# Layer normalisations moved from VectorE to ScalarE, a shorter quantisation and maxima split, and shifted slots in an attention-plus-FFN block

## The diff under test

Five edits. (1) The twelve scaled and shifted 128x128 pieces of an ending's three normalisations go from VectorE, which took `(x - mean) * rstd`, to ScalarE, which takes `rstd * x + shift`; GpSimd makes `shift = -mean * rstd` in two further small operations per normalisation. (2) The marking of values past 448 takes two VectorE steps in place of four: one scaling by 3.4e38 / 470, then by 0, and the addition. (3) The split of the maxima drops its negation; the three extra rows of the keys hold -1 in place of 1. (4) The transposition of the maxima is put one step later, and the copies behind it too. (5) The pieces of the ending stand in other slots, most of them about four steps sooner.

```diff
-        MAXIMA_AT = (0, 1)
-        PE_C, DVE_C, POOL_C, ACT_C = 4, 47, 10, 5
-        NORMED_AT, OUTPUT_AT, QUANTIZED_AT, FFN_AT = (3, 2), (6, 1), (13, 3), (14, 1)
+        MAXIMA_AT = (0, 2)
+        PE_C, DVE_C, POOL_C, ACT_C = 4, 33, 16, 17
+        NORMED_AT, OUTPUT_AT, QUANTIZED_AT, FFN_AT = (3, 2), (5, 3), (12, 3), (13, 1)
...
# TensorE, step()
-                    if (t, i) == (1, 0) and G in PIECES_AT:
+                    if (t, i) == ((2, 0) if c == 3 else (1, 0)) and G in PIECES_AT:
+                        if c == 3 and not first:
+                            pe.wait_ge(c_act, ACT_C * (b - 1) + 13)
                         project(*PIECES_AT[G], mt_copied, G + 1)
...
# ScalarE, ending()
+                def normalize(dst, x, tiles, at, ready):
+                    hold(act, c_pool, POOL_C * b + ready)
+                    for t in tiles:
+                        nc.scalar.activation(dst[:, t, :], x[:, t, :], ACT.Identity, scale=rstd[:, t:t + 1],
+                                             bias=shift[:, t:t + 1]).then_inc(c_act, 1)
+                for n, (first_half, second_half) in enumerate((((7, 2), (7, 3)), ((10, 2), (10, 3)), ((15, 2), (15, 3)))):
+                    dst, x, at, ready = ((x1, x1, 1, 6), (x2, x1, 5, 12), (x1, x2, 13, 16))[n]
+                    if (slot, j) == first_half:
+                        normalize(dst, x, (0, 1), at, ready)
+                    if (slot, j) == second_half:
+                        normalize(dst, x, (2, 3), at, ready)
...
# GpSimd, split_maxima()
-                pool.tensor_scalar(mneg[:, :], m, -1.0, None, ALU.mult).then_inc(msplit, 1)
+                pool.tensor_copy(mpart(0), m).then_inc(msplit, 1)
                 hold(pool, msplit, x(1))
-                pool.tensor_copy(mpart(0), mneg[:, :]).then_inc(msplit, 1)
+                tt(mleft[:, :], m, mpart(0), ALU.subtract).then_inc(msplit, 1)
...
# GpSimd, reciprocal_root()
                     pool.tensor_scalar(ve[:, :], mv[:, :, 1], EPS, None, ALU.add).then_inc(c_pool, 1)
+                    pool.tensor_scalar(shift[:, :], mv[:, :, 0], -1.0, None, ALU.mult).then_inc(c_pool, 1)
                     hold(pool, c_pool, POOL_C * b + n)
                     nc.gpsimd.tensor_tensor(rstd[:, :], ve[:, :], neghalf[:, :], ALU.pow).then_inc(c_pool, 1)
+                    hold(pool, c_pool, POOL_C * b + n + 2)
+                    nc.gpsimd.tensor_tensor(shift[:, :], shift[:, :], rstd[:, :], ALU.mult).then_inc(c_pool, 1)
...
# VectorE, quantize()
                     if k == 5:
-                        ins = v.tensor_tensor(t1, a, a, ALU.mult)
+                        ins = v.tensor_scalar(t1, a, 3.4e38 / 470.0, 0.0, ALU.mult, ALU.mult)
                     if k == 6:
-                        ins = v.tensor_scalar(t1, t1, 448.0 ** 2, 3e38, ALU.is_gt, ALU.mult)
-                    if k == 7:
-                        ins = v.tensor_scalar(t1, t1, 3e38, 0.0, ALU.mult, ALU.mult)
-                    if k == 8:
                         ins = v.tensor_tensor(dst, a, t1, ALU.add)
-            QUANTIZE_AT = {(12, 1): (1, 2), (12, 2): (2, 4), (12, 3): (4, 5), (13, 0): (5, 6),
-                           (13, 1): (6, 8), (13, 2): (8, 9)}
+            QUANTIZE_AT = {(11, 2): (1, 2), (11, 3): (2, 3), (12, 0): (3, 4), (12, 1): (4, 5), (12, 2): (5, 7)}
...
# VectorE, ending()
-                def normalize(dst, x, at, ready):
-                    n[0] = at
-                    settle()
-                    hold(dve, c_pool, POOL_C * b + ready)
-                    for t in range(NT):
-                        step(v.tensor_scalar(dst[:, t, :], x[:, t, :], mv[:, t, 0:1], rstd[:, t:t + 1],
-                                             ALU.subtract, ALU.mult), False)
-                if here == (8, 2):
-                    normalize(x1, x1, 9, 4)
-                if here == (11, 1):
-                    normalize(x2, x1, 21, 8)
-                if here == (15, 4):
-                    normalize(x1, x2, 43, 10)
```

More of the change, by code:

```diff
@@ L99, in attention_block @@
         mx = sb("mx", [P, 2, GH * NT])
-        mneg = sb("mneg", [P, GH * NT])
+        mleft = sb("mleft", [P, GH * NT])
         mparts = sb("mparts", [P, P], bf16)
@@ L148, in attention_block @@
         rstd = sb("rstd", [P, NT])
+        shift = sb("shift", [P, NT])
         q1 = sb("q1", [P, NT, D])
@@ L395, in write_out @@
             def write_out(b):
-                hold(sp, c_dve, DVE_C * b + DVE_C)
+                hold(sp, c_act, ACT_C * b + ACT_C)
                 sp.dma_start(out[b].rearrange("(t p) d -> p t d", p=P), x1[:, :, :]).then_inc(out_done, 16)
@@ L509, in maxima_t @@
             def maxima_t(b, c, first):
-                hold(pe, msplit, 20 * b + 5 * (c + 1))
+                hold(pe, msplit, 16 * b + 4 * (c + 1))
                 if not (first and c < 2):
@@ L543, in ending @@
                 if (slot, i) == QUANTIZED_AT:
-                    after_dve(33)
+                    after_dve(23)
                     for t in range(NT):
@@ L548, in ending @@
                 if (slot, i) == FFN_AT:
-                    hold(pe, c_act, ACT_C * b + 4)
+                    hold(pe, c_act, ACT_C * b + 12)
                     for t in range(NT):
@@ L615, in step @@
                     G = 4 * b + c
-                    if (t, i) == (1, 0) and G in PIECES_AT:
+                    if (t, i) == ((2, 0) if c == 3 else (1, 0)) and G in PIECES_AT:
+                        if c == 3 and not first:
+                            pe.wait_ge(c_act, ACT_C * (b - 1) + 13)
                         project(*PIECES_AT[G], mt_copied, G + 1)
-                    if (t, i) == {1: (2, 1), 3: (1, 3)}.get(c, (3, 1)) and G in PIECES_AT:
+                    if (t, i) == ((1, 3) if c == 1 else (3, 1)) and G in PIECES_AT:
                         hold(pe, proj_copied, piece(*PIECES_AT[G]))
@@ L623, in step @@
                         if c == 3 and not first:
-                            hold(pe, c_act, ACT_C * (b - 1) + 5)
+                            hold(pe, c_act, ACT_C * (b - 1) + 13)
                         turn_contexts(b, c - 1, DVE_C * (b - 1) + 1 if c == 1 and not first else 0)
@@ L694, in ending @@
                     nc.scalar.activation(cnT[:, :], MB[:, :], ACT.Copy).then_inc(c_act, 1)
-                if (slot, j) == (11, 3):
-                    hold(act, c_dve, DVE_C * b + 25)
+                def normalize(dst, x, tiles, at, ready):
[9 more added lines that the diff above has]
+                        normalize(dst, x, (2, 3), at, ready)
+                if (slot, j) == (11, 0):
+                    hold(act, c_act, ACT_C * b + 9)
                     nc.scalar.activation(xb[:, :, :], x2[:, :, :], ACT.Copy).then_inc(c_act, 1)
-                if (slot, j) == (12, 0):
-                    hold(act, c_act, ACT_C * b + 2)
+                if (slot, j) == (11, 1):
+                    hold(act, c_act, ACT_C * b + 10)
                     nc.scalar.activation(q1[:, :, :], xb[:, :, :], ACT.Copy, scale=rs_sb[:, 0:1]).then_inc(c_act, 1)
-                if (slot, j) == (14, 0):
+                if (slot, j) == (13, 0):
                     hold(act, c_pe, PE_C * b + 3)
                     nc.scalar.activation(xqT[:, :], MBh[:, 0:S], ACT.Copy).then_inc(c_act, 1)
-                if (slot, j) == (14, 3):
+                if (slot, j) == (13, 3):
                     hold(act, c_pe, PE_C * b + PE_C)
-                    hold(act, c_act, ACT_C * b + 4)
                     product = MB[:, :].rearrange("p (t n) -> p t n", t=NT)
@@ L751, in body @@
                                 copy_contexts(b, c - 1)
-                            if (t, j) == ((0, 1) if last and c == NG - 1 else (0, 2)):
+                            if (t, j) == ((0, 1) if last and c == NG - 1 else (0, 3)):
                                 place_maxima(b, c)
@@ L755, in body @@
                             now, prior = PIECES_AT.get(G), PIECES_AT.get(G - 1)
-                            if now and (t, j) == (1, 1):
+                            if now and (t, j) == ((2, 1) if c == 3 else (1, 1)):
                                 copy_proj(*now)
@@ L786, in _ @@
             pool.wait_ge(const_set, 4)
-            pool.memset(stack(slice(KR, KR + MP), 0), 1.0).then_inc(const_set, 1)
+            pool.memset(stack(slice(KR, KR + MP), 0), -1.0).then_inc(const_set, 1)
             plains = Kst[0:KE, 0:NG * KW].rearrange("p (g n) -> p g n", g=NG)[:, :, PLAIN_AT:FACE].bitcast(fp32)
@@ L835, in split_maxima @@
                 m = mx[:, g % 2, :]
-                x = lambda k: 20 * b + (5 * c + k)
+                x = lambda k: 16 * b + (4 * c + k)
                 tt = nc.gpsimd.tensor_tensor
@@ L839, in split_maxima @@
                 hold(pool, mt_ready, 4 * b + c)
-                pool.tensor_scalar(mneg[:, :], m, -1.0, None, ALU.mult).then_inc(msplit, 1)
+                pool.tensor_copy(mpart(0), m).then_inc(msplit, 1)
                 hold(pool, msplit, x(1))
```

(71 more changed lines are left out.)

## What the kernel has to compute

```python
attn = softmax(q @ k.T * SCALE + ENT * (eq @ ek.T) * SCALE * decay)   # decay = exp(-0.1 |i - j|)
mixed = v + SUP*a*cos(p)*sup + SUP*a*sin(p)*roll(sup, 1)              # sup = v @ mix, per head
res = hs + (attn @ mixed) @ Wo.T + bo
x = layernorm(hs + (layernorm(res) * ln_g + ln_b))
y = dot(fp8_e4m3(bf16(x) / s_in), fp8_e4m3(kernel / s_k)) * (s_in * s_k)   # values past the fp8 range become NaN
out = layernorm(x + (bf16(y) + bias))
```

## The kernel as it stood

| what | value |
|---|---|
| time, median of 3 runs | 443.1 us (441.25 to 444.37) |
| profiled execution: its time / its span | 443.36 us / 441.6 us |
| PE (TensorE) busy | 326.9 us, 74% |
| DVE (VectorE) busy | 310.2 us, 70% |
| ACT (ScalarE) busy | 195.3 us, 44% |
| POOL (GpSimd) busy | 205.8 us, 47% |
| granted TensorE clock, mean | 0.844 of full |
| in 85 to 395 us: PE / DVE / ACT / POOL busy | 273.0 / 247.6 / 166.6 / 161.0 of 310 us |
| in 395 to 442 us: PE / DVE / ACT / POOL busy | 16.4 / 19.7 / 14.7 / 10.1 of 47 us |

### One profiled run, no edit

The page is one execution under the profiler, slowest core; times in us unless marked ns, Lnnn a source line. Parts: engine busy times, 40 slices in busy tenths (PEclk is TensorE's granted clock), DMA queues, the critical chain, the costliest instruction groups (busy, mean ns, idle before and its releaser), DMA issues. The chain is left out here.

```text
span 441.6 us, 6346 instructions
## 1 busy us (share of the span) xinstructions
PE 326.9 (74%) x2055; PEld 165.2 (37%) x2055; DVE 310.2 (70%) x868; ACT 195.3 (44%) x338; POOL 205.8 (47%) x274
## 2 busy tenths in 40 slices
PE   0846008659999999998879799969797998969201
PEld 0335006224444444453335344524353554424100
DVE  2665056984888787778897667876987878955353
ACT  0340040013757566575555365634553555568111
POOL 7353034664465567746443756472315424623221
PEclk9956557555999999999898689995988999989855
DMA  7278989270167574738926056498060700000000
GB/s 235 56 247 242 216 299 268 57 154 0 23 137 178 144 153 89 212 120 190 236 84 142 27 108 190 143 189 168 9 147 27 154 4 2 1 3 2 24 0 24
DMA packets 40035, 51.92 MB, mean 118 GB/s; under 512 B 5817, under 2 KB 33081, under 8 KB 39993
## 3 DMA queue, kind: packets, MB, share of 16 engines
q1 hardware_dynamic: 38050, 51.13, 46.7%
q10 hardware_dynamic: 1952, 0.40, 0.5%
HBM read 31.10 MB, written 19.92 MB: 116 GB/s over the span
## 5 line engine op out<-in xcount | busy, mean ns | idle before, releaser
L1107 DVE CUSTOM_DVE_ANT_0 sheet<-SB,sheet 128x512 f32<-128x512 f32 x256 | 169.9, 687 | 49.2 <-PE SB L454 29.9
L683 ACT ACTIVATE PT<-ST 128x512 f32<-128x512 f32 x248 | 143.4, 599 | 128.7 <-PE ST L494 86.8
L830 POOL TENSOR_TENSOR Rm<-sheet,mx 128x512 f32<-128x512 f32 x64 | 67.3, 1051 | 101.6 <-DVE mx L1107 70.4
L489 PE MATMUL ST<-id_sb,Rm 128*128 128x128 f32 x248 | 78.4, 316 | 10.4 <-DMA Qst<-mrows 8.2
L505 PE MATMUL CB<-PT,Vst 128*32 128x512 f32 x512 | 73.6, 649 | 0.4 <-ACT PT L683 0.4
L454 PE MATMUL SB<-Kst,Qst 96*128 96x256 bf16 (+1 forms) x192 | 65.7, 342 | 10.2 <-DVE mx L1107 9.9
L456 PE MATMUL SB<-Kst,Qst 96*128 96x256 bf16 (+1 forms) x192 | 64.8, 338 | 0.0
L491 PE MATMUL ST<-Qst,Kst 99*128 99x384 bf16 (+2 forms) x186 | 55.0, 296 | 0.0
L494 PE MATMUL ST<-Qst,Kst 99*128 99x128 bf16 (+2 forms) x186 | 52.2, 281 | 0.0
L489 PEld LDWEIGHTS ST<-id_sb,Rm 128*128 128x128 f32 x248 | 36.8, 148 | 38.4 <-ACT PT L683 17.5
L1097 DVE TENSOR_TENSOR sheet<-EB,fix_sb 128x512 f32<-128x512 f32 x64 | 44.0, 687 | 5.0
(11 more groups left out here) (158 smaller groups left out, 403.0 us busy)
## 6 DMA issues: line engine op xcount, KB each, us to landing
Kst<-stacks SPq DMA_DIRECT2D x32, 384.0 KB, 5.8
Qst<-stacks SPq DMA_DIRECT2D x32, 384.0 KB, 8.3
stacks<-parts SPq DMA_DIRECT2D x18, 384.0 KB, 3.3
stacks<-parts SPq DMA_DIRECT2D x18, 256.0 KB, 3.3
stacks<-parts SPq DMA_DIRECT2D x18, 128.0 KB, 3.1
stacks<-Rm SPq DMA_DIRECT2D x6, 384.0 KB, 3.3
stacks<-Rm SPq DMA_DIRECT2D x6, 256.0 KB, 3.4
Kst<-stacks SPq DMA_DIRECT2D x16, 96.0 KB, 8.6
```

The costliest lines, as they stand in the source:

```text
L489: s = mm(bank[:, tile], Rm[:, rm_slot(b, c, j), t, :], id_sb[:, :], start=True, stop=True, is_transpose=True)
L683: nc.scalar.activation(PT[:, t % 2, j, :], turned_bank(b, c, 4 * t + j)[:, :], ACT.Exp).then_inc(exp_ready, 1)
L830: nc.gpsimd.tensor_tensor(Rm[:, rm_slot(b, c, j), :, :], scored_diag[j % 2], m, ALU.subtract).then_inc(rm_ready, 1)
L1107: v.tensor_tensor_reduce(out=scored(j % 2, t), in0=score_bank(4 * j + t)[:, :], in1=window(t), scale=1.0, scalar=NEG, op0=ALU.add, op1=ALU ...
```

## On the chip

New time over old: 1.010, so slower.

Over 20 runs of each kernel the change took 444.28 us (median, 439.88 to 446.6) and the kernel before 440.52 us (435.08 to 445.27): ratio 1.010, 95% interval 1.0067 to 1.0133. The ratio leaves out executions more than 1.5% above the fastest of their kernel (6 of the 20 before, 1 of the change's), so it says 4.4 us where the medians of all 20 differ by 3.8. The change is slower, by about 4.4 us.

What follows compares the result with a forecast made beforehand. TensorE was taken as the loop's tightest engine (273 of 310 us), waiting for VectorE and GpSimd, with a serial last ending. 4 + 7 - 0.6 - 2 gave about 8 us less: 435 us, range 426 to 444.

Steps and rivals of the forecast that it cites:

- TensorE's wait for the split maxima: In the loop: 13.3 us in 14 waits, mostly ended by a smaller GpSimd split and later transposition; 7 us gained.
- ScalarE's 36 pieces in the loop: Normalising pieces at an estimated 0.3 us each, in front of exponentials that hold TensorE's two banks; 2 us lost.
- VectorE's relief: In the loop VectorE sheds some 16 us of work and some 6 us of reciprocal-root stalls; 4 us gained.
- The prediction's own rival: In the loop ScalarE stands for GpSimd's shift, stalling TensorE about 1 us per half normalisation: about 450 us; slower 0.12.
- The last ending: Serial chain behind the loop: GpSimd's added operations cost 1.8 us, quantisation gives back 1.2; net 0.6 us longer.
- the quantisation: In the last ending, VectorE's squares and scalings dropped four times; 1.2 us given back.

## Looking back

### Why the prediction was wrong

It forecast about 8 us less (435 us, worked out from 443.1 us, the median of three executions), from four terms; the measured outcome is about 4.4 us more. The main cause: normalising on ScalarE put 36 pieces into the loop, behind a chain on GpSimd and ahead of the exponentials that TensorE needs next. With only those pieces back on VectorE the kernel took 437.5 us against the change's 444.28 (ratios to before 0.9963 and 1.010), about 6.0 us less, 1.6 of it in the last ending. That run also splits the miss of some 12.8 us: about 6.4 lie in the move of the pieces in the loop (forecast as 4 gained and 2 lost, measured 4.4 lost), 1.0 in the last ending, and the remaining 5.4 in the gain of 7 us that was told for the split of the maxima (this kernel is 1.6 us below the one before), each give or take some 2 us.

- TensorE's wait for the split maxima, 13.3 us, counted as a gain of 7 us. This step failed, and it is the largest term. The wait went down to 1.5 us as told, but the time did not follow: with these edits alone on the kernel before, the ratio was 0.9967 (0.9913 to 1.002). TensorE then stood for exponentials instead (2.2 us before, 11.4 with these edits alone). Of those 21 waits, 6 (4.1 us in all) end 1.4 us ahead of the transposition of the maxima and 9 (3.9 us) end 3.5 us behind it: TensorE only came sooner to the exponentials that it needs around that place. Over the whole loop (from 85 us to the last copy of `CT`) TensorE was idle for 38.4 us before, 38.5 with these edits alone and 40.4 in the change, so the waits took other names and did not shrink. The prediction took a wait in the profile for a gain without asking what stood behind it; it looked for the wait to come back at the DMA, whose share only went from 8.2 to 9.0 us.
- ScalarE's 36 pieces in the loop, counted as 2 us lost, against 4 us gained by VectorE's relief. This step failed too: the two together were to gain 2 us and lost about 4.4, with 6.6 us more of TensorE's waits for exponentials than with the pieces on VectorE. The prediction's own rival named the way (ScalarE, in fixed order, stands for the shift ahead of exponentials), and priced it at about 1 us of TensorE's time for each of 18 half normalisations; measured, TensorE's waits for exponentials close behind them come to 7.0 us, 0.4 us each. Nor is it the standing alone. With the pieces one step later the standing fell from 9.8 to 4.0 us, and the kernel still took 1.0076 of before. With half the work (one instruction for two tiles) it took 0.9993. With constants in place of GpSimd's results, so that the same pieces run in ScalarE's own gaps, 0.9855. As these runs and traces read, a piece costs when the shift comes only as the next scores are due.
- A piece was put at 0.3 us and measured 0.487. The Trainium skill, "ScalarE: Activation LUTs", section "What ACT_TABLE_LOAD costs", gives 186 ns + 0.833 ns per element, about 93 ns more for each per-partition operand, and 93 ns of overlap back to back: an estimate by these figures is 479 ns for 128 elements and two such operands, and 1.64 us for four pieces. This case's trace agrees: 487 ns, and 1.65 us for four.
- VectorE's relief by itself was not measured. TensorE's wait for VectorE's maxima fell by 3.1 us only in the change. But the kernel with constants, in which VectorE is relieved and the pieces do not hang on GpSimd, is at 0.9855 of before, about 6.4 us less, and its last ending is about as long as the change's (34.9 and 34.2 us); so its loop gains some 8 us, near the 9 that the prediction told for the loop. Its three first outputs are not normalised, it frees everything behind the shift as well, and it was executed four times; which term the gain belongs to stays open. The Trainium skill, "Perfetto Trace Analysis", section "Optimizing Scalar/DVE Operations", says that with VectorE saturated, offloading some work to ScalarE may make sense; here VectorE was busy 248 of 310 us in the loop, and the move cost time.
- The last ending, forecast 0.6 us longer. It grew by 1.6. The two further GpSimd operations cost 0.42 us each time (0.6 was counted), so 1.3; the quantisation gave back the 1.2 that was told; but ScalarE's four pieces took 1.65 us where VectorE's 1.1 had been assumed, which is 1.6 us over three normalisations.

Open: the slots that moved were not tried alone. The normalisations on ScalarE at the old slots, with the old split and quantisation, took 457.16 us (1.040), so the new slots may be a good part of why the change is not worse; but that kernel put the third normalisation in one step, and so is no clean measure of the slots. The 10.8 us by which constants beat the change are also only in part explained: in the two traces the loop is 8.3 us shorter (313.45 and 321.7 us), of which 3.3 are TensorE's idle time (37.1 and 40.4 us) and 4.9 the busy time of the same matmuls (276.35 and 281.28 us), at a mean granted clock of 0.94 and 0.93.

### What to carry to other kernels

A wait that an engine shows is worth something only up to the next thing that the same instruction, or the one behind it, would wait for; look for when that was ready before counting the wait as a gain. Work moved to a less busy engine is cheap only if its inputs are there when that engine has a gap: on an engine that works in a fixed order the gap was lost here both to standing in front of the piece and to letting the next urgent instruction go first. When one wait shrinks, look at the engine's idle time in all: here it lay between 37 and 42 us in the loop of all eight traces, while the names of the waits changed. In repeated executions that differ by 2%, compare medians, and use a trace for what waits for what.

### What the runs showed of the hardware that was not expected

The spread between executions went with TensorE's granted clock. In 19 executions of the kernel before, the four longest (444.6 to 445.58 us) had a mean clock of 0.834 to 0.838 of full, the three shortest (434.97 to 436.94 us) 0.857 to 0.861. In the traces the clock fell to half, 1.2 of 2.4 GHz, in stretches of the loop, and not in the same places each time. At the end of the second sequence, from 246 to 254 us, it was at half in the change (busy us of each engine, then clock, DMA share, GB/s):

```profile
246.00:254.00 8.00, 8.00 (x31) 3.44 (x30) 3.00 (x8) 2.10 (x4) 3.40 (x3) 0.50 0.02 5
```

and full in the kernel with constants, which did 54 matmuls in that stretch in place of 31 (not quite the same work, as it is some us ahead):

```profile
246.00:254.00 8.00, 7.63 (x54) 3.52 (x46) 5.67 (x18) 4.38 (x9) 4.92 (x4) 1.00 0.10 14
```

Before its fall in the change, at about 244 us, TensorE had stood 0.66 and 0.54 us for exponentials, between 242.1 and 244.1 us; a third wait, 0.33 us, ended at 245.46 us, when the clock was at half already (0.50 from 245 to 246 us). The Trainium skill, "TensorE: Matmul & The Clock Gate", Part 1, gives the same two levels, 1.2 and 2.4 GHz. In the kernel before the clock was at half there too. Whether a removed wait also removes such a fall could not be told from one trace of each kernel.
